# Experts of a two-layer graph network on Trainium2: a region of memory per expert, scatters in five groups, slices made ahead, 128-row transfers

### Which function is being tuned?

```python
# layer 0, slice attention (H = 8 heads, 64 slices each)
slice_weights = jax.nn.softmax((x_mid @ W_slice + b_slice) / temp, axis=-1)
slice_token = jnp.einsum('bhnc,bhng->bhgc', fx_mid, slice_weights)
...
out_x = jnp.einsum('bhgc,bhng->bhnc', out_slice, slice_weights)

# layer 1, experts (E = 8, hidden 512, the two best of each row)
probs = jax.nn.softmax(xf @ gate_w + gate_b, axis=-1)
top2_vals, top2_idx = jax.lax.top_k(probs, 2)
cw = zeros.at[arange(N)[:, None], top2_idx].add(top2_vals)
for e in range(8):
    h = gelu(xf @ W1[e] + b1[e]);  y = h @ W2[e] + b2[e]
    acc = acc + cw[:, e:e+1] * y
```

### Which lines change?

It has three parts.

1. **Slices made ahead.** `xn` gets three buffers, the loops are written out for 50 tiles, and the orders change. PE: logits of n+1, weights of n, turn of n+2, sums of n. ACT: exp of n, norm of n+2, copy of the weights of n, copy of the turned tile n+2.

2. **Experts in regions and groups.** Each expert owns a region of `CAP` = 6272 rows of `moe_in`, so a row's place is its region plus its count within the expert, and doesn't depend on the other experts. The sum, the statistics, the norm, the gate, the ranks and the places (`choose`) are made per group of ten tiles; PE counts within a group with one triangular and nine all-ones matmuls and one for all earlier groups; GpSimd scatters a group as soon as its places are made. The separate blocks for sum and statistics go, and ACT now copies the turned tiles. The chunks' addresses are a list that SP loads into registers. `moe_in` (now 8 x 6272 rows) is filled with ones in the slice stage by SP, eight transfers, and SP waits for them there; the fill of the early stage shrinks to 384 rows of `moe_out`.

3. **128 rows.** `space` (now the accumulator of the relational stage), `back`, `place` and `place_in` have 128 partitions; the three rows beyond 125 go to and come from spare rows.

```diff
-                    sp.dma_start(m.moe_in.rearrange("(p a) (h c) -> p (a h) c", p=LANES, h=2),
-                                 m.ones[:, :].unsqueeze(1).broadcast_to((128, 2 * MC, 128))).then_inc(s_fill, 16)
+                    sp.dma_start(m.moe_out[MC * LANES:, :].rearrange("(p a) (h c) -> p (a h) c", p=LANES, h=2),
+                                 m.ones[:, :].unsqueeze(1).broadcast_to((128, 6, 128))).then_inc(s_fill, 16)
...
+                for e in range(NE):
+                    sp.dma_start(m.moe_in[CAP * e:CAP * e + CAP, :].rearrange("(p a) (h c) -> p (a h) c", p=LANES, h=2),
+                                 m.ones[:, :].unsqueeze(1).broadcast_to((128, 2 * CAP // LANES, 128))).then_inc(s_fill, 16)
+                sp.wait_ge(s_fill, 16 * NE)
...
+                def norm(n):
+                    if n >= 3:
+                        act.wait_ge(s_sum, n - 2)
+                    act.activation(xn[n % 3][:, 0:C], m.x[:, n, :], ACT.Identity, scale=m.rstd[:, n:n + 1],
+                                   bias=m.nmr[:, n:n + 1]).then_inc(s_xn, 1)
+
+                def copy_xt(n):
                     act.wait_ge(s_tr, n + 1)
+                    if n >= 2:
+                        act.wait_ge(s_log, n - 1)
+                    act.copy(xt[n % 2][:, :, :].rearrange("p c n -> p (c n)"), p_t[:, 0:2 * P]).then_inc(s_xt, 1)
+
+                norm(0)
+                copy_xt(0)
+                norm(1)
+                copy_xt(1)
+                for n in range(NT):
                     act.wait_ge(s_sub, n + 1)
+                    act.activation(w[n % 2][:, :], w[n % 2][:, :], ACT.Exp).then_inc(s_exp, 1)
+                    if n + 2 < NT:
+                        norm(n + 2)
                     act.wait_ge(s_wt, n + 1)
+                    act.copy(swt[:, n, :, :].rearrange("p o n -> p (o n)"), p_w[:, 0:4 * P]).then_inc(s_swt, 1)
+                    if n + 2 < NT:
+                        copy_xt(n + 2)
...
+                def logits(n):
                     pe.wait_ge(s_xt, n + 1)
+                    if n >= 2:
                         pe.wait_ge(s_sub, n - 1)
                     for c in range(2):
+                        pe.matmul(p_l[n % 2][0:P, :], xt[n % 2][:, c, :], w_log[:, c, :], start=c == 0, stop=False)
+                    pe.matmul(p_l[n % 2][0:P, :], m.ones3[:, 0:P], b_log[:, :], start=False, stop=True).then_inc(s_log, 1)
...
+                turn(0)
+                turn(1)
+                logits(0)
+                for n in range(NT):
+                    if n + 1 < NT:
+                        logits(n + 1)
                     pe.wait_ge(s_sw, n + 1)
+                    if n >= 1:
                         pe.wait_ge(s_swt, n)
                     for o in range(4):
+                        mm = pe.transpose(p_w[:, P * o:P * o + P], w[n % 2][:, 128 * o:128 * o + 128], m.ident[0:P, 0:P])
                     mm.then_inc(s_wt, 1)
+                    if n + 2 < NT:
+                        turn(n + 2)
                     for o in range(4):
+                        mm = pe.matmul(p_s[o][:, 0:C + 1], w[n % 2][:, 128 * o:128 * o + 128], xn[n % 3][:, :],
                                        start=False, stop=False, skip_group_check=True)
                     mm.then_inc(s_sum, 1)
...
+                sp.wait_ge(s_place, 1)
+                starts = {}
                 for c in range(MC + LA):
                     if c < MC:
+                        if c % MG == 0:
+                            starts = nc.values_load_multi_w_load_instructions(
+                                chunk_at[0:1, c:c + MG], engines=[mybir.EngineType.SP], min_val=0, max_val=NE * CAP - LANES,
+                                skip_runtime_bounds_check_because="made at most the last chunk of the last region")[1]
                         if c >= RX:
                             sp.wait_ge(s_tc, c - RX + 1)
-                        sp.dma_start(xs[:, c % RX, :], m.moe_in[LANES * c:LANES * c + LANES, :]).then_inc(s_xs[c % RX], 16)
+                        sp.dma_start(xs[:, c % RX, :], m.moe_in[bass.ds(starts[c % MG], LANES), :]).then_inc(s_xs[c % RX], 16)
...
+                root(0)
+                for g in range(groups):
+                    act.wait_ge(s_norm, g + 1)
+                    for i in range(half * g, half * g + half):
+                        for n in (2 * i, 2 * i + 1):
+                            ins = act.activation(xn[:, n, :], m.x[:, n, :], ACT.Identity, scale=m.rstd[:, n:n + 1],
+                                                 bias=m.nmr[:, n:n + 1])
+                        ins.then_inc(s_xn, 1)
+                        if i > half * g:
+                            copy_turned(i - 1)
+                    copy_turned(half * g + half - 1)
+                    if g + 1 < groups:
+                        root(g + 1)
+                    exps(g)
...
                 for n in range(NT):
+                    if n % GT == 0:
+                        pool.wait_ge(s_xn, half * (n // GT + 1))
+                        pool.wait_ge(s_in, n // GT + 1)
                     for k in range(2):
-                        pool.indirect_dma_start(out=m.moe_in, out_offset=bass.IndirectOffsetOnAxis(ap=place[:, k, n:n + 1], axis=0),
-                                                in_=xn[:, n, :], in_offset=None).then_inc(s_scat, 16)
+                        pool.indirect_dma_start(out=m.moe_in, out_offset=bass.IndirectOffsetOnAxis(ap=place_in[:, k, n:n + 1], axis=0),
+                                                in_=space[:, n, :], in_offset=None).then_inc(s_scat, 16)
+                pool.wait_ge(s_place, 2)
...
+                def choose(g):
+                    ranks(g)
+                    dve.drain()
+                    chosen = sel[:, GT * g:GT * g + GT, :]
+                    dve.tensor_scalar(chosen, rank[:, GT * g:GT * g + GT, :], 2.0, None, ALU.is_lt).then_inc(s_sel, 1)
+                    dve.drain()
+                    dve.tensor_reduce(sel_part[:, :], chosen.rearrange("p t e -> p e t"), AX.X, ALU.add)
+                    dve.drain()
+                    dve.wait_ge(s_pos, g + 1)
+                    at = run[0][:, 0:GT, :]
+                    dve.tensor_tensor(at, p_pos[g % 2], region[:, :].unsqueeze(1).broadcast_to((P, GT, NE)), ALU.add)
+                    dve.tensor_tensor(sel_sum[:, :], sel_sum[:, :], sel_part[:, :], ALU.add).then_inc(s_tot, 1)
+                    dve.drain()
+                    for k in range(2):
+                        dve.scalar_tensor_tensor(out=run[1][:, GT * k:GT * k + GT, :], in0=rank[:, GT * g:GT * g + GT, :],
+                                                 scalar=float(k), in1=at, op0=ALU.is_equal, op1=ALU.mult)
+                    dve.drain()
+                    here = place_f[:, :, GT * g:GT * g + GT]
+                    dve.tensor_reduce(here, run[1][:, 0:2 * GT, :].rearrange("p (k t) e -> p k t e", k=2), AX.X, ALU.add)
+                    dve.drain()
+                    dve.tensor_copy(place_in[0:P, :, GT * g:GT * g + GT], here).then_inc(s_in, 1)
...
+                for g in range(groups):
+                    if g + 1 < groups:
+                        add(g + 1)
+                    logits(g)
+                    if g + 1 < groups:
+                        norm(g + 1)
+                    choose(g)
...
+                def positions(g):
+                    pe.wait_ge(s_sel, g + 1)
+                    if g >= 1:
+                        pe.wait_ge(s_tot, g)
+                    if g >= 2:
+                        pe.wait_ge(s_in, g - 1)
+                    p, chosen = p_pos[g % 2], sel[:, GT * g:GT * g + GT, :]
+                    mm = pe.matmul(p, tri[:, :], chosen, start=True, stop=False, skip_group_check=True)
+                    if g >= 1:
+                        mm = pe.matmul(p, full[:, :], sel_sum[:, :].unsqueeze(1).broadcast_to((P, GT, NE)), start=False,
+                                       stop=False, skip_group_check=True)
+                    for t in range(GT - 1):
+                        mm = pe.matmul(p[:, t + 1:GT, :], full[:, :], chosen[:, t:t + 1, :].broadcast_to((P, GT - 1 - t, NE)),
+                                       start=False, stop=t == GT - 2, skip_group_check=True)
+                    mm.then_inc(s_pos, 1)
...
+                    if i % half == half - 1:
+                        gate(i)
+                    if i >= half and i % half == 2:
+                        positions(i // half - 1)
```

234 lines of the change are left out of this document (114 added, 120 removed).

### What does the profiler show before the change?

The page is one execution under the profiler, slowest core; times in us unless marked ns, Lnnn a source line. Parts: engine busy times, 40 slices in busy tenths (PEclk is TensorE's granted clock), DMA queues, the critical chain, the costliest instruction groups (busy, mean ns, idle before and its releaser), DMA issues. The chain is left out here.

```text
span 7683.4 us, 87333 instructions
## 1 busy us (share of the span) xinstructions
PE 5374.4 (70%) x25164; PEld 3713.1 (48%) x25164; DVE 5151.8 (67%) x11681; ACT 1872.6 (24%) x4564; POOL 3468.0 (45%) x3441
## 2 busy tenths in 40 slices
PE   5877774555555655534789978997999999951991
PEld 2446663333333443422464434444777777841661
DVE  6457777888888877775447677777676767760332
ACT  0233333222222332312314400010222222210220
POOL 0000003777777777740000076666776767715006
PEclk8998886777777777767989989999999999965995
DMA  4100003445455555540003332232333333332223
GB/s 140 50 29 1 1 1 80 123 125 125 124 125 126 135 132 129 131 88 20 0 25 129 133 98 84 82 87 83 95 99 94 99 93 99 98 66 85 63 63 109
DMA packets 310191, 665.92 MB, mean 87 GB/s; under 512 B 77974, under 2 KB 173964, under 8 KB 302717
## 3 DMA queue, kind: packets, MB, share of 16 engines
q0 software_dynamic: 180352, 455.22, 23.7%
q1 hardware_dynamic: 129383, 205.31, 7.8%
HBM read 546.52 MB, written 113.55 MB: 86 GB/s over the span
## 5 line engine op out<-in xcount | busy, mean ns | idle before, releaser
L2054 POOL DMA_INDIRECT ag_rows<-table,row_src x1612 | 1591.0, 987 | 1747.0 <-POOLq L2849 1022.9
L1142 POOL DMA_INDIRECT at_rows<-table,row_dst x1612 | 1634.4, 1014 | 491.0 <-issue 448.9
L1308 PE MATMUL at_p_a<-at_rows,at_hot 128*125 128x264 f32 x3224 | 1139.4, 512 | 998.0 <-issue 987.3
L1308 PEld LDWEIGHTS at_p_a<-at_rows,at_hot 128*125 128x125 f32 x3224 | 710.1, 246 | 1185.4 <-issue 1045.9
L1271 DVE TENSOR_TENSOR acc<-acc,at_p_a 125x264 f32 x1612 | 687.3, 426 | 244.4 <-PE at_p_a L1308 101.5
L2164 DVE TENSOR_TENSOR mo_prod<-mo_far,mo_twice 125x256 f32<-125x256 f32 x1600 | 580.2, 419 | 51.5 <-issue 45.0
L2424 PE MATMUL mo_p_e<-ag_rows,ag_hot 128*125 128x256 f32 x1612 | 465.2, 413 | 150.3 <-DVE acc L2263 84.7
L1094 POOL PARTITION_ALL_REDUCE sb_top<-sb_top x1 | 0.4, 397 | 1221.4 <-DVE sb_top L1065 1221.4
L1258 DVE TENSOR_TENSOR at_rows<-at_rows 128x1024 f32<-128x1024 f32 x496 | 496.7, 1022 | 21.8 <-ACT at_rows L1190 21.1
L2263 DVE TENSOR_TENSOR acc<-acc,mo_p_e 125x256 f32 x806 | 336.8, 418 | 249.3 <-PE mo_p_e L2424 100.5
L2424 PE MATMUL mo_p_m<-ag_rows,ag_hot 128*125 128x256 f32 x1612 | 461.4, 410 | 42.0 <-DVE acc L2263 41.3
(11 more groups left out here) (490 smaller groups left out, 9776.7 us busy)
## 6 DMA issues: line engine op xcount, KB each, us to landing
at_wide<-node_t SPq DMA_DIRECT2D x124, 406.2 KB
table<-rt_row SPq DMA_DIRECT2D x50, 1000.0 KB
at_rows<-table,row_dst POOLq DMA_INDIRECT x1612
ag_rows<-table,row_src POOLq DMA_INDIRECT x1612, 2.8
moe_in<-ones SPq DMA_DIRECT2D x1, 13440.0 KB
ex_space<-moe_in SPq DMA_DIRECT2D x105, 128.0 KB, 2.2
moe_out<-ex_space SPq DMA_DIRECT2D x105, 128.0 KB, 1.7
table<-row SPq DMA_DIRECT2D x50, 128.9 KB
```

The costliest lines, as they stand in the source:

```text
L1142: pool.indirect_dma_start(out=rows[n % 3][:, g, :], out_offset=None, in_=m.table0, in_offset=bass.IndirectOffsetOnAxis(ap=row_i[:, n * G + ...
L1308: pe.matmul(p_a[k % BANKS][0:P, 0:TW], hot[n % 2][:, g, :], rows[n % 3][:, g, :], start=True, stop=True).then_inc(s_agg, 1)
L2054: pool.indirect_dma_start(out=rows[:, i % RING, j, :], out_offset=None, in_=m.table1, in_offset=bass.IndirectOffsetOnAxis(ap=row_i[:, 2 * ...
```

### How fast was the old version?

| | |
|---|---|
| median of three runs | 7695.04 us |
| the profiled execution | 7685.26 us, span 7683.4 us |
| PE busy / share | 5374.4 us, 70% |
| DVE busy / share | 5151.8 us, 67% |
| GpSimd busy / share | 3468.0 us, 45% |
| ACT busy / share | 1872.6 us, 24% |
| mean granted TensorE clock | 0.844 of full speed |

### What happened to the run time?

Faster: a run takes 3.6% less time than it did.

The changed kernel takes 7415.66 us (median of 4 runs, 7413.79 to 7423.18), the kernel before on the same chip 7692.85 us (4 runs). The ratio is 0.9641, 95% interval 0.9624 to 0.9658: faster by 277 us. 7441 was forecast, with 7400 to 7510 as its range. The profiled execution took 7417.5 us, its span 7415.7 us (7683.4 before).

The account below looks back on a forecast made before the run. No engine bounds the whole; a ring of waits sets the slices. Slices -95, early fill -17 and experts -142 sum to -254, taking 7695 (profiled 7685.3 plus 9.7 to the median) to 7441 us, range 7400 to 7510.

Parts of the forecast that it names:

- The ring in the slices: Slices: a ring of waits, exp behind the next tile's norm, sets 6.43 us per tile; reordering gives 4.5, -95 us.
- TensorE's need: Slices: TensorE's packed work per tile, taken from the chunk loop plus a bias matmul of 0.21 us: 4.31 us.
- second ring: Slices: DVE and ACT operations for one tile, from logits to weights, with gaps of about 0.07: 4.2 us.
- stop short: Rival, slices: DVE-ACT ring longer or tails count, 5.07 us per tile instead of 4.5, kernel 7469 us; chance 0.17.
- The fill hidden under the slices: Slice stage: 51.4 MB at 290 GB/s take 177 us beside a stage of about 231 us; cost 0.
- instructions wait behind the fill: Rival, slices: instruction pages share DMA queues with the fill, giving back up to all of 95 us, 7536; chance 0.06.
- The early fill: Early stage: with the large fill moved, DVE's 17.72 us wait for the table store goes; -17 us, bounds -10 and -20.7.
- Experts' start: Experts: the first group's places are ready earlier, so scatters start 100 us sooner; bounds 85 and 103.
- Scatters: Experts: scatters of 128 rows follow each other every 1.37 us instead of 1.56; -19 us.
- the two pauses: Experts' scatters: two pauses expected to remain, raising the spacing from 1.30 to 1.37 us.
- Registers: Experts: SP loads 15 addresses between last scatter and first chunk, +3 us; the later six cost 0.
- Gathers: End of experts: gathers of 128 rows go from 1.51 to 1.26 us apart; -25 us.

Follow-up runs that it names:

- The moved fill: The kernel before with its early fill of 13.8 MB issued in the slice stage instead, nothing else changed: 7669.81 us, ratio 0.9971.
- the doubled fill: The changed kernel with a second 51.4 MB fill, to a tensor nobody reads, behind the first in the slice stage: 7528.94 us.
- one iota more: The kernel before with one added GpSimd iota, into an unread tile, behind the experts' two affine_selects: 7680.69 us, ratio 0.9992.
- bias under the scatters: The changed kernel with rows and register loads moved earlier, b1 loaded during the last 40 scatters, first reciprocal before the iota wait: 7403.97 us, ratio 0.9635.

### Why was the prediction right, step by step?

- **The ring in the slices** was the cause of 6.43 us, and undoing it made TensorE the bound. The period is 4.59, taken 4.5. TensorE's need was put at 4.31, though, and the 4.5 came of an allowance for a second ring, so that the number is closer than its working. The mis-sized term is TensorE's need: the logits' passes and the bias matmul take 1.82 + 0.35 us where the sum had 1.72 + 0.21. The small matmul costs more than half a pass; the run without it gives 0.44 us back. The sums' 1.74 and the transposes' 0.70 were put at 1.73 and 0.65. The second ring was put too long: the pieces that the prediction names add up to 3.6 us and its gaps, and 3.93 is measured. The rival "stop short" needed tails that count; 4.61 from starts and 4.59 measured leave no room for it.
- **The fill hidden under the slices**: right in every number that was given (290 GB/s, over before the stage ends, nothing on the slices). The rival "instructions wait behind the fill" falls with 4.59 us with and without it.
- **The early fill**: -17 was the wait alone. The moved fill by itself measures 20.5, all but the upper bound: the prediction let nothing follow from TensorE's standing still, and the row behind the wait then ran at half clock, 3 us.
- **Experts' start**: -100 forecast, -100.9 measured, and not by luck: the first norm starts 11.9 us behind the first sum, 11.3 forecast, and the places are ready 36.5 us behind it, 38.5 forecast. Groups are 21.0 us, 22.6 forecast, and GpSimd never waits for one.
- **Scatters**: -19 forecast, -25.4. They came 1.30 us apart (128.8 / 99), as put, but the two pauses, for which 0.07 us per scatter was added, did not come. They belong to scatters of 125 rows.
- **Registers**: the +3 is nothing. SP's load (about 1.9 us between b1 and the rows) costs nothing, because the first chunk's rows land behind b1's 2 MB in both kernels. The price was taken from a row of TensorE, where nothing else was under way, and was not held against the transfer that ends last there. The later six loads cost nothing either, as forecast: from the first second-layer matmul to the first gather it is 7521.6 - 7086.3 = 435.3 us before and 7279.5 - 6844.3 = 435.2 after. The stretch's -3.5 has two other parts. Last scatter to first hidden matmul is 7073.59 - 7058.1 = 15.5 us before and 14.1 after, and the 1.4 are the last scatter's faster landing: with 125-row scatters in the changed kernel it is 15.4. The other 2 are the second row of hidden matmuls, slow before and fast after, which is luck of the two executions.
- **Gathers**: -25 forecast, -24.3 measured; the end -1 and -1.3.
- **Missed altogether**: the 6.6 us at the start, through the iotas that the change adds to the experts, which the prediction did not name. Where they stand they cost about 1.1 us, which are inside the measured -100.9; their main effect is at the other end of the program.

The terms that stand add up to -6.6 - 20.8 - 89.6 - 100.9 - 25.4 - 3.5 - 24.3 - 1.3 = -272.4. What remains, -2.6 in the attention and +7.3 in the relational mix, is no part of the change: first sum behind last maximum came after 2887.7 to 2901.8 us in seven profiles of kernels with the new experts (the doubled fill left aside), and after 2894.5 to 2921.6 in five with the old ones, three of whose profiled executions were 20 to 36 us above their medians. Whether the new accumulator of 128 partitions shortens that stage a little is left open; that it lengthens it is not borne out. The medians differ by 277 and not by 268, because the profile of before was 7.6 us below its median of these runs (7685.3 against 7692.85), that of the changed kernel 1.9 above.

The forecast of 7441 missed by 25 us, and the stretches make 14 of them: the start, the early fill, the scatters and the registers came out better by 6.6, 3.8, 6.4 and 6.5 us, the attention, no part of the change, by 2.6, the slices and the relational stage worse by 5.4 and 7.3, the rest is small. The other 11 or 12 are the step from the profile to the median, put at +9.7 us from the runs before and -1.9 in the changed kernel. No mechanism of the prediction failed but that of the registers, and what it left out is the load at the start.

### What carries over to other kernels?

Where no engine is full, find the wait whose releaser is itself waiting in order behind something that has no tie to it (exp behind the next tile's norm), and move that one piece; then expect the packed engine's need, taken from starts and with every small matmul in it, as the new period. A transfer that nobody wants soon belongs beside a stage that moves no data, and its length against that stage is the first number to check. Price a new instruction against what ends last at its place: a load of 15 values into registers stood bare for 3.3 us on TensorE and cost nothing on SP, beside a transfer that ended later. Before a difference of 2 us in a stretch is given to a change, look at the granted clock in both profiles.

### What did the runs show of the hardware?

- The first iota waits 6.75 us (6.75 to 6.96 in four profiles) where the kernel's last load of GpSimd code was for an all-reduce, and 0.31 us where it was for an iota; one added iota makes the difference. GpSimd thus seems to keep loaded code from one execution to the next. In the middle of the program the load took 9.56 us (one iota more), 9.91 (changed kernel) and 10.82 (bias under the scatters).
- One hundred scatters of 125 rows hold two pauses of 3.5 us, 61 to 62 us apart, in all five profiles of kernels with the old experts and again when the changed kernel sends 125; one hundred of 128 rows hold none in seven profiles. Gathers of 125 rows hold none either. The cause was not tried.
- A fill at 290 GB/s left TensorE, DVE and ACT unchanged to 0.01 us per tile, while the 2 MB of b1 under the scatters delayed single landings to 7.8 us, 2.4 being the median.
- While TensorE does the gate's small matmuls (47.6 us busy in the window 6690 to 6820 of the changed kernel), and while it idles under the doubled fill from 3780 to 3800, its granted clock is 0.50 (1.2 GHz). The first chunk's four hidden passes then take 3.62 us, 1.72 at full clock; the chunks' slow start is in both kernels, and lasts for one more row of hidden matmuls in some executions.
